# Query products of cross attention formed pair by pair inside the turns, router rows normalised along the way, last stage in 14 columns

## The edit

- The query product is made per pair with the features as the stationary operand, so that its result has the rows on the partitions. Its weights (`units`, 128 x 192 for each of the four features) hold W_qv without its column mean beside W_qv times the router's first weights, both centred; they are formed once, during attention and in the transition to cross attention. The residual is in the weight of the first feature, and the bias is a tile of its own. One product of 192 columns thus gives the centred row and the router's hidden row before scaling.
- From turn 2 on, every turn carries the four products of the pair two turns back, in two halves, before and after the last two context groups. Every second turn also carries the softmax over the rows of two pairs (`shifted`, `batch_exp`, `batch_weights`), its turning and the `heads` products. The last turn is written out in its own order.
- Inverse deviations of these rows are computed on VectorE by three Newton steps in place of ScalarE's square root, in groups of 4, 4, 4, 2 and 2 pairs; the work on the first three groups falls into turns 5 to 14, but for one step of the third, and the rest into and behind the last turn.
- The scale and bias of the router's layernorm become the scale and bias operands of the gelu, which now acts on turned tiles.
- The rows in DRAM are those of the 1792 real tokens, and the last stage works in 14 columns. The residual is added in the expert stage from the gathered row once per chosen expert, so that the sum is twice the wanted one: the gates are doubled and the last layernorm's epsilon is four times as large. Gathers run in a ring of 8 buffers instead of 4, and the loops of TensorE and VectorE in the expert stage have bodies of 8 tiles.

```diff
 
-    RING = 4
-    yd = nc.dram_tensor("expert_rows", (2 * NT, D), F32, kind="Internal").ap()
-    x2d = nc.dram_tensor("x2_rows", (2 * NT, D + E), F32, kind="Internal").ap()
+    RING = 8
+    OUT_RING = 4
+    TOKENS = B * T
+    PARTS = [(0, 4), (4, 9), (9, FULL)]
+    GROUPS = [(0, 4), (4, 8), (8, 12), (12, FULL)]
...
+            def with_heads(d):
+                pool.wait_ge(h_heads_kept, d + 1)
+                if d >= 2:
+                    pool.wait_ge(c_query, 2 * d - 2)
+                u = 2 * d % 4
+                pool.tensor_tensor(x4[:, u:u + 2].rearrange("p t (b i) -> p (t b) i", b=2),
+                                   xnT[:, 2 * d:2 * d + 2].rearrange("p t (b i) -> p (t b) i", b=2),
+                                   hcb[:, 4 * d:4 * d + 4].unsqueeze(2).broadcast_to([P, 4, HALF]),
+                                   ALU.mult).then_inc(h_x4, 1)
...
+            def batch_exp(d):
+                act.wait_ge(h_shifted, d + 1)
+                if d >= 1:
+                    act.wait_ge(h_weights_turned, d)
+                act.activation(ba[:, :, 0:T], rT[:, :, 0:T], ACT.Exp).then_inc(h_exp, 1)
+
+            def x2_rows(n):
+                act.wait_ge(c_inverse, n + 1)
+                for t in range(*FINISHED[n]):
+                    last = act.activation(x2[:, t], x2[:, t], ACT.Copy, scale=rstd[:, t:t + 1])
+                last.then_inc(d_rows_normed, 1)
+
...
                     turned_x(p + 2)
                     turned_ctx(p + 2, p % 2, 4)
+                if p in (6, 10, 14):
+                    x2_rows(p // 4 - 1)
                 if p + 1 < PAIRS:
                     for g in range(NG):
...
+            def gelu(n, bank, first, end):
+
+                act.wait_ge(r_hidden_turned, n)
+                act.activation(hrT[:, first:end].rearrange("p q n -> p (q n)"), PS[:, bank, 0:(end - first) * P],
+                               ACT.Gelu_apprx_tanh, bias=lnbT[:, :], scale=lnsT[:, :]).then_inc(r_gelu, 1)
...
+            def turn_weights(d):
+                pe.wait_ge(h_weights, d + 1)
+                pe.transpose(psB, ba[:, :, :].rearrange("p u i -> p (u i)"), ident[0:2, 0:2]).then_inc(h_weights_turned, 1)
+
+            def heads(d):
+                pe.wait_ge(h_weight_cols, d + 1)
+                pe.wait_ge(b_rows_kept, 2 * d + 2)
+                pe.wait_ge(b_exp, NG * (2 * d + 1) + 2)
+                for j in range(2):
+                    last = pe.matmul(psH[:, 2 * j:2 * j + 2], rows[:, 2 * d + j], wcol[:, 2 * d + j], start=True, stop=True)
+                last.then_inc(h_heads, 1)
+
+            def query(c, psP, parts, first, last):
+                features = (xnT[:, c], hqT[:, c], x3[:, c], x4[:, c % 4])
+                for k in parts:
+                    if k == 1:
+                        pe.wait_ge(b_hqT, c + 1)
+                    if k == 2:
+                        pe.wait_ge(h_x3, c + 1)
+                    if k == 3:
+                        pe.wait_ge(h_x4, c // 2 + 1)
+                    done = pe.matmul(psP, features[k], units[:, k], start=(k == first), stop=(k == last))
+                if k == last:
+                    done.then_inc(c_query, 1)
+
+            def query_rows(c, *parts):
+                pe.wait_ge(b_exp, NG * (c + 3))
+                query(c, psP, parts, 0, 3)
+
...
+                if p % 2 == 1:
+                    turn_row_max(p // 2)
                 turn_exp(p, 1)
                 if p >= 1:
                     turn_hq(p - 1)
                 next_ctx(2, 3)
                 turn_exp(p, 2)
+                if p >= 2:
+                    query_rows(p - 2, 0, 1)
                 if p + 2 < PAIRS:
                     turn_x(p + 2)
                 next_ctx(4, 5)
-                if p + 1 < PAIRS:
-                    for g in range(NG):
-                        similarities(p + 1, g)
+                if p % 2 == 1:
+                    turn_weights(p // 2)
+                if p >= 2:
+                    query_rows(p - 2, 2, 3)
+                if p % 2 == 1:
+                    heads(p // 2)
+                for g in range(NG):
+                    similarities(p + 1, g)
                 for g in range(NG):
                     values(p, g)
...
+            def unit_products(bank, *parts):
+                for i, k in enumerate(parts):
+                    dst = PS[:, bank, i * (P + R1):(i + 1) * (P + R1)]
+                    last = pe.matmul(dst, wqvT[:, k], centre[:, :], start=True, stop=(k > 0))
+                    if k == 0:
+                        last = pe.matmul(dst, ident[:, :], centre[:, :], start=False, stop=True)
+                last.then_inc(m_made, 1)
...
+            pe.wait_ge(a_squared, PAIRS)
+            pe.wait_ge(a_v_kept, 2 * PAIRS)
+            pe.wait_ge(m_constants, 3)
+            pe.matmul(PS[:, 2, 0:P + R1], bqv_cols[:, :], centre[:, :], start=True, stop=True).then_inc(m_made, 1)
             numerators(PAIRS - 2, 0)
             kv_and_turn(PAIRS - 1, 1)
             pe.wait_ge(a_shifted, 2 * PAIRS)
+            pe.wait_ge(m_kept, 2)
+            unit_products(5, 0, 1)
...
-            for p in range(PAIRS):
+            for p in range(PAIRS - 1):
                 cross(p)
-            turn_hq(PAIRS - 1)
...
+            p = PAIRS - 1
+            turn_exp(p, 0)
+            turn_row_max(p // 2)
+            turn_exp(p, 1)
+            turn_hq(p - 1)
+            query_rows(p - 2, 0, 1, 2, 3)
+            turn_hidden(2, 0, 0, 4)
+            turn_exp(p, 2)
+            turn_weights(p // 2)
+            values(p, 0)
+            values(p, 1)
+            heads(p // 2)
+            values(p, 2)
+            turn_hidden(3, 1, 4, 6)
+            pe.wait_ge(h_heads_kept, p // 2 + 1)
+            query(p - 1, PS[:, 3, 0:P + R1], (0, 1, 2), 0, 3)
+            turn_hq(p)
+            query(p - 1, PS[:, 3, 0:P + R1], (3,), 0, 3)
+            query(p, PS[:, 2, 0:P + R1], (0, 3, 1, 2), 0, 2)
+            logits(1, 7, 0, 4).then_inc(r_logits, 1)
+            pe.wait_ge(c_kept, p - 1)
+            logits(2, 4, 4, 6)
+            turn_hidden(4, 5, 6, 7)
+            turn_hidden(5, 6, 7, 8)
+            logits(3, 4, 6, 7)
+            logits(4, 4, 7, 8).then_inc(r_logits, 1)
...
-            tiles(pe, KT - 1, RING, expert_tile)
+            tiles(pe, KT - 1, RING, expert_tile, head=RING)
...
+            def keep_query(c, psP):
+                dve.wait_ge(c_query, c + 1)
+                if c == 0:
+                    dve.wait_ge(m_kept, 3)
+                dve.tensor_tensor(zu[:, c], psP, unit_bias[:, :], ALU.add).then_inc(c_kept, 1)
+                dve.wait_ge(c_kept, c + 1)
+                dve.bn_stats(st[:, c], x2[:, c]).then_inc(c_stats, 1)
+
+            def inverse_roots(out, part, eps, done, n):
+
+                link(dve.tensor_scalar(spread[:, part], mv[:, part, 1], eps, None, ALU.add))
+                link(dve.tensor_scalar(root[:, part].bitcast(I32), spread[:, part].bitcast(I32), 1, None,
+                                       ALU.logical_shift_right))
+                link(dve.tensor_scalar(out[:, part].bitcast(I32), root[:, part].bitcast(I32), -1.0, float(0x5f3759df),
+                                       ALU.mult, ALU.add))
+                for i in range(3):
+                    link(dve.tensor_tensor(root[:, part], out[:, part], out[:, part], ALU.mult))
+                    link(dve.scalar_tensor_tensor(out=root[:, part], in0=root[:, part], scalar=-0.5, in1=spread[:, part],
+                                                  op0=ALU.mult, op1=ALU.mult))
+                    better = dve.scalar_tensor_tensor(out=out[:, part], in0=root[:, part], scalar=1.5, in1=out[:, part],
+                                                      op0=ALU.add, op1=ALU.mult)
+                    if i < 2:
+                        link(better)
+                better.then_inc(done, 1)
+                dve.wait_ge(done, n)
+
+            def row_inverses(n):
+                first, end = FINISHED[n]
+                dve.wait_ge(c_stats, end)
+                link(moments(first, end))
+                inverse_roots(rstd, slice(first, end), 1e-5, c_inverse, n + 1)
+
...
+            def hidden_stats(n):
+                first, end = FINISHED[n]
+                part = slice(first, end)
+                if n == 0:
+                    dve.wait_ge(m_units_centred, 2)
+                h = hidden[:, part]
+                link(dve.tensor_tensor(h, h, rstd[:, part].unsqueeze(2).broadcast_to([P, end - first, R1]), ALU.mult))
+                link(dve.tensor_tensor(h, h, br1_b[:, :].unsqueeze(1).broadcast_to([P, end - first, R1]), ALU.add))
+                for t in range(first, end):
+                    last = dve.bn_stats(st[:, t], hidden[:, t])
+                link(last)
+                link(moments(first, end))
+
+            def hidden_normed(n):
+                first, end = FINISHED[n]
+                part = slice(first, end)
+                inverse_roots(rstat, part, 1e-6, r_inverse, n + 1)
```

(164 more changed lines are left out.)

463 lines of the change are left out of this document (170 added, 293 removed).

## The computation

```python
def xattn(encoder_hc, decoder_hq, ...):     # encoder_hc: the 56 rows, decoder_hq: the 1500 of the context
    Sim = (encoder_hc @ w1)[:, :, None] + (decoder_hq @ w2)[:, None, :] + einsum('bid,bjd->bij', encoder_hc * w3, decoder_hq) + b_sim[0]
    hq_hat = einsum('bij,bjd->bid', softmax(Sim, axis=2), decoder_hq)
    Batt = softmax(max(Sim, axis=2), axis=1)
    hc_bar = einsum('bi,bid->bd', Batt, encoder_hc)[:, None, :]
    feats = concatenate([encoder_hc, hq_hat, encoder_hc * hq_hat, encoder_hc * hc_bar], axis=-1)
    return feats @ W_qv + b_qv
def ffn(x, ...):
    h = layernorm_eps6(x @ Wr1 + br1) * ln_scale + ln_bias
    logits = gelu(h) @ Wr2 + br2            # top 2 of 8 experts, their probabilities scaled to a sum of 1
    return sum over the chosen e of mask[e] * ((x1 * gelu(x2)) @ W2[e] + b2[e]),  x1, x2 = split(x @ W1[e] + b1[e])
x = layernorm(x + attn(x)); x = layernorm(x + xattn(x, ctx)); x = layernorm(x + ffn(x))
```

## The kernel as it stood

| | us |
| --- | --- |
| median of 3 runs (446.66 to 447.35) | 446.76 |
| the profiled execution | 446.7 |
| its span | 445.0 |
| TensorE busy | 381.7 (86%) |
| VectorE busy | 314.7 (71%) |
| ScalarE busy | 225.8 (51%) |
| GpSimd busy | 137.8 (31%) |
| TensorE's share of the chain that ended last | 72% |

### Its profile

How to read it: one execution, slowest core, us unless ns; L and a number is a source line. 1 busy time by engine, 2 the same in 40 slices (tenths; PEclk the granted TensorE clock), 3 DMA queues, 4 the chain that set the end, 5 groups by cost and what they waited for, 6 DMA issues and landing times.

```text
span 445.0 us, 10341 instructions
## 1 busy us (share of the span) xinstructions
PE 381.7 (86%) x3237; PEld 301.5 (68%) x3238; DVE 314.7 (71%) x990; ACT 225.8 (51%) x585; POOL 137.8 (31%) x189
## 2 busy tenths in 40 slices
PE   8999999989999999999999898351499999999900
PEld 4566666557788877888876565240499999999800
DVE  3899999967856677666675347679367777777736
ACT  3555555525455554455553415443266666666504
POOL 4233211200010000110001030306737677777341
PEclk9999999999999999999999999555599999999965
DMA  5999920000555666556630330701111111112053
GB/s 126 212 247 226 375 85 1 0 2 1 140 141 160 182 159 187 148 141 152 186 80 1 91 100 0 186 5 12 29 29 42 46 46 46 49 39 52 16 187 85
DMA packets 33972, 44.64 MB, mean 100 GB/s; under 512 B 12650, under 2 KB 26733, under 8 KB 33932
## 3 DMA queue, kind: packets, MB, share of 16 engines
q1 hardware_dynamic: 31548, 39.78, 34.7%
q0 software_dynamic: 2240, 4.28, 4.0%
q10 hardware_dynamic: 144, 0.07, 0.1%
HBM read 38.74 MB, written 5.70 MB: 100 GB/s over the span
## 4 chain that ended last, share of the span: by engine, by line
PE 72%; DVE 16%; issue 4%; POOL 3%; ACT 3%; DMA 2%; DVEq 0%; ACTq 0%; SPq 0%; POOLq 0%
PE PS L1246 14%; PE PS L1063 10%; PE PS L1013 9%; PE PS L1041 9%; PE PS L1256 7%; PE PS L1025 5%; PE PS L988 3%; PE PS L1132 2%; PE PS L944 2%; DVE mx L1333 2%; POOL turned L619 2%; PE PS L979 1%; DVE phi L1344 1%; PE PS L955 1%; PE PS L937 1%
## 5 line engine op out<-in xcount | busy, mean ns | idle before, releaser
L1246 PE MATMUL PS<-xgT,arena 128*128 128x128 f32 x560 | 70.5, 281 | 0.0
L1246 PEld LDWEIGHTS PS<-xgT,arena 128*128 128x128 f32 x560 | 67.7, 198 | 0.0
L742 ACT ACTIVATE mid<-PS,nm 128x500 f32<-128x500 f32 x48 | 31.9, 673 | 51.8 <-DVE nm L1418 51.8
L1405 DVE COPY turned<-PS 128x500 f32<-128x500 f32 x48 | 32.5, 677 | 35.3 <-PE PS L1013 34.6
L1013 PE MATMUL PS<-ident,arena 125*128 125x125 f32 x384 | 51.5, 275 | 1.4 <-DVE turned L1405 0.7
L1041 PEld LDWEIGHTS PS<-arena,mid 125*64 125x64 f32 x768 | 43.0, 137 | 8.4 <-issue 8.3
L1013 PEld LDWEIGHTS PS<-ident,arena 125*128 125x128 f32 x384 | 41.3, 141 | 6.9 <-issue 3.2
L883 ACT ACTIVATE turned<-PS,b1c 128x128 f32<-128x128 f32 x140 | 39.9, 367 | 11.7 <-PE PS L1246 10.5
L573 POOL TENSOR_TENSOR rm_all<-rs,nm 128x1 f32<-128x1 f32 x16 | 3.7, 231 | 135.6 <-DVE nm L1418 135.6
L1041 PE MATMUL PS<-arena,mid 125*64 125x128 f32 x768 | 44.7, 273 | 0.0
L1707 DVE SCALAR_TENSOR_TENSOR turned<-PS,b1c,turned 128x128 f32<-128x128 f32 x140 | 39.4, 344 | 7.4 <-PE PS L1246 3.9
(11 more groups left out here) (227 smaller groups left out, 675.4 us busy)
## 6 DMA issues: line engine op xcount, KB each, us to landing
arena<-in_ctx SPq DMA_DIRECT2D x32, 672.0 KB
w1s<-in_L_ffn_W SPq DMA_DIRECT2D x8, 512.0 KB, 7.4
arena<-in_ctx SPq DMA_DIRECT2D x32, 78.0 KB
arena<-in_L_ffn_W SPq DMA_DIRECT2D x8, 256.0 KB, 4.8
x_rows<-xnT SPq DMA_DIRECT2D x2, 1024.0 KB, 7.0
wide<-expert_rows SPq DMA_DIRECT2D x8, 256.0 KB, 4.8
wide<-in_x SPq DMA_DIRECT2D x2, 448.0 KB
out<-wide SPq DMA_DIRECT2D x8, 112.0 KB
```

The costliest lines, as they stand in the source:

```text
L1246: last = pe.matmul(PS[:, 1 + 2 * u + half, c * P:(c + 1) * P], w1t[:, u, half * F + c * P:half * F + (c + 1) * P], xgT[:, u], start=True, ...
L1405: dve.tensor_copy(cxT[:, u, g // 3, g % 3 * W:(g % 3 + 1) * W], psC[:, 1]).then_inc(b_ctx_odd, 1)
```

## Forecast, written ahead of the run

The prediction took TensorE to bound the kernel in cross attention. Its terms, +27 - 23.5 + 2 - 4 - 1, gave about 0.5 us slower; expecting some waits to hide, it forecast 445.5 us, range 440.5 to 451.5.

## Measured

Change in run time: +1.8%.

| | before | after |
| --- | --- | --- |
| median, us | 446.71 (445.86 to 447.35, 4 runs) | 455.48 (452.12 to 456.82, 4 runs) |
| ratio, 95% interval | | 1.0183 (1.013 to 1.0236) |
| the profiled execution, us | 446.7 | 456.48 |
| its span, us | 445.0 | 454.7 |

What follows compares the result with a forecast made beforehand.

Steps and rivals of the forecast that it cites:

- turns +27: Cross attention turns: query products 18 us, batch softmaxes 7 and inverse roots 2 make them 27 us longer.
- stretch behind them -23.5: From the end of the values of pair 14, the router's logits come at 24.5 us instead of 48, gaining 23.5.
- transition +2: Transition to cross attention: forming the new weights costs 2 us, as TensorE is 94% busy there.
- last stage -4: Tail: losing GpSimd's 1.26 us sum on the path, half a group and one longer row pass saves 4 us.
- experts -1: Expert stage: the longer ring gives about 1 us.
- the softmax with its small products: Eight batch softmaxes, one per two turns: small matmuls and a VectorE wait, about 1 us in each of seven turns, 7.
- the inverse roots: Turns: twelve linked VectorE operations, 2.4 us, against 1.97 us idle before a context copy; small overrun in five turns, 2 us.
- the shading: Whole kernel: some charged waits will hide, so the sum of about 0.5 us slower became slightly faster, 445.5 us.
- the bound: Cross attention turns: TensorE bounds the kernel, never idle, one turn following the next every 9.58 us.
- the price of the query products: Turns: a 192-column product takes about 0.34 us, a pair's four about 1.35, so thirteen turns pay 18 us.
- The rival that the prediction named: VectorE's linked chains delay copies in nearly every turn, 0.4 us more per turn, ending at 450.5 us; slower overall had 0.37.

## Afterwards

### Why the prediction was wrong

**The main cause.** Moving the query products, the softmax over the rows and the normalisation into the turns of cross attention shortened the stretch behind them by 22.5 us (48.15 to 25.6) and lengthened turns 1 to 14 by 33.0 (133.13 to 166.14; a turn runs from the end of one pair's similarities to the end of the next pair's). With the two VectorE chains left out of the turns (the softmax over the rows and the Newton steps of five inverse roots) the turns took 154.02 us and the kernel 441.5, 1.2% faster than before; with them it is 1.8% slower. So TensorE's added products alone cost 20.9 us, nearly all of the gain, and the other 12.1 decide the sign. Of these some 2 us are TensorE's own small turnings for the softmax (an estimate from their length) and 1.7 a slow clock in turn 1; the rest are waits for the chains. The earnings in the experts and the last stage (1.4 and 1.9 us) do not cover them.

**Where the sum went wrong.** Forecast: turns +27, stretch behind them -23.5, transition +2, last stage -4, experts -1, in all +0.5, then shaded to -1.2. Measured between the two traces: +33.0, -22.5, +2.4, -1.9, -1.4, and 0.1 elsewhere, in all +9.7. The turns are the step that failed: query products 16.5 for 18, the softmax with its small products 11.0 for 7, the inverse roots 5.3 for 2. The last stage missed by 2.1, the shading by 1.7 more.

**Right: the bound and the price of the query products.** The prediction said that TensorE is never idle in a turn, and that a pair's four products cost 1.35 us. The two turns with nothing new but them (2 and 4) went from 9.58 to 10.85, 1.27 us each; it priced thirteen turns at 18 us, and at 1.27 they cost 16.5. In turn 1, which carries none of them, TensorE did wait even before the change (busy for 9.98 of 10.74 us).

**Right: the stretch behind the turns.** It forecast 24.5 us from the values of pair 14 to the logits, and 17.5 of VectorE alone. The trace shows 25.6, with VectorE gapless for 17.8 (288.67 to 306.44). Counting linked operations at 0.2 us worked here, where VectorE waited for nobody.

**Wrong: the softmax over the rows, at 1 us in each of seven turns.** In the odd turns from 3 on the figure nearly held, 12.0 against 10.85. Leaving the softmax out gave back 0.55 us of that, and 0.6 stayed: that is TensorE's small products of the rows with their weights, 128 x 2 each, which are busy for 0.61 us per turn. But turn 1 rose by 4.1 us (10.74 to 14.87), or 2.5 (to 13.21) where the clock held, and not by 1. There the kernel before already has VectorE in a chain of Newton steps for pairs 4 to 15, so that VectorE copies a context group only at 117.34 that TensorE began to turn at 114.88; the softmax comes on top. TensorE waits 0.60, 0.61 and 0.70 us for a copy, for the weights and for their columns, and in one of the two traces of this kernel its clock then fell for the similarities.

**Wrong: inverse roots at 2 us in all.** The step that failed is "in five turns it overruns a little": 1.97 us of VectorE's idle time ahead of a context copy were set against a root of 2.4 us, 0.4 over in each of five turns. In the trace moments and root take 3.19 us ahead of that copy in turn 6 (174.53 to 177.72), since the moments take 0.40 and the first link 0.61 instead of 0.2. The copy starts 1.1 us later than in the kernel without the Newton steps, and TensorE waits 0.50 us for it before its next context group. Without the Newton steps the five even turns fell by 0.9 to 1.1 us each and the sum of the turns by 5.3. The Trainium skill's page "Perfetto Trace Analysis", section "Optimizing Scalar/DVE Operations", says that an operation of VectorE has an overhead per instruction and that grouping into larger operations can help; the trace agrees: a Newton step on 4 columns takes 0.16 us and on 12 columns 0.17, so a root over 12 columns costs hardly more than one over 4.

**Wrong: the last stage at -4.** It gave 1.9. From TensorE's last product to the first sum it gained 0.7 us (7.69 to 6.96), although GpSimd's 1.26 had left the path: the first load landed 3.42 us after its issue began instead of 2.97. Behind it the gain was 1.2: the second load came 0.88 us late for VectorE, and ScalarE, which now normalises all four columns of a group, ended last. With VectorE's rows and even loads put back this stretch was 0.6 us shorter. The transition cost 2.4 us (1.3 in the repeated run) for a forecast of 2, the experts gave 1.4 for 1.

**Wrong: the shading.** The sum of the terms was 0.5 us slower, and the point was moved to 1.2 us faster because some waits would hide. The forecast of a turn had charged too little wait, not too much. In an odd turn most of the softmax's waits do hide behind the query products, since with one product instead of four TensorE waits 0.35 and 0.69 us and the turn still takes 11.84, against 12.0 with four; but without the softmax it takes 11.45. Behind an inverse root nothing hid: turn 6 is 1.0 us longer than turn 4, which has no root, with four products (11.82 against 10.85) and with one (10.89 against 9.90). The rival that the prediction named, VectorE's chains delaying nearly every turn by 0.4 us more, came closest in price: beside the query products the turns cost 16.5 us (33.0 less 16.5) where 9 were forecast, 7.5 more, and the rival had 5 more. Its mechanism did not come true: turns 2 and 4 were not delayed at all, and nearly all the excess lies in turn 1 and behind the five roots.

**Open.** The repeated run of the same kernel took 452.6 us against 455.5. Of the 4.4 us between the two traced spans (454.7 and 450.3), 1.7 lie in turn 1 with its slow clock, 1.1 before the turns, 1.2 in the experts and 0.4 elsewhere; the experts are a stage in which the first trace had 0.59 of full clock in the second four us and the repeated one 0.91. What starts the difference before the turns was not tried.

### What to carry to other kernels

Work moved into the shadow of another engine can cost time though both engines have room: in turn 6, behind an inverse root, VectorE was busy for 9.75 and TensorE for 11.27 of 11.82 us, and yet the turn was 1.0 us longer than turn 4, which has no root before it. What counted was the place of the chain, 3.19 us of linked operations ahead of a copy with 1.97 us of idle time before it. So set a chain against the idle time ahead of the next copy that the other engine needs, and look at the turns where most falls together, here turn 1 and those behind an inverse root, not at the mean turn. A chain of dependent operations on a few columns is priced by its count, 0.2 us a link here; running it once over all columns, or behind a stage where it is alone, should be cheaper, which no run here tried. A move that costs the bounding engine 20.9 us to gain 22.5 has no margin left for waits; see first what it earns with the chains left out.

### What the runs showed of the hardware

TensorE's granted clock fell inside a stage in which it was busy for most of the time. In turn 1 of the first trace of the changed kernel it averaged 0.69 of full speed from 124 to 128 us, behind three waits of 0.6 to 0.7 us; in the repeated run, with the same program, it did not fall. Of the five traces with the softmax in turn 1 it fell there in three (0.65, 0.66 and 0.69 in these four us) and stayed at 1.00 in two; in the two without it, it stayed too. With three of four query products left out it fell in turns 1, 7 and 11, and turn 7 took 14.03 us where it had taken 12.21: less work on TensorE made a turn longer. The Trainium skill's page "TensorE: Matmul & The Clock Gate", section "HAM oscillation", tells of kernels whose TensorE falls back to the slow clock while it waits and starts the next burst cold. This case agrees in kind: each of these falls follows waits for VectorE, though the longest was 0.70 us, and waits of the same length in the repeated run brought none.

A matmul with only two columns is not cheap in float32. The products of the rows with their weights, two matmuls of 128 x 2 in four instructions, kept TensorE busy for 0.61 us, nearly half of what four products of 192 columns cost. That share stayed in the odd turns when the softmax was left out.
